# Decoder layer: the attention step's engine queues reordered, the next batch's first gate half computed at the step's end, the keys' sum on GpSimd

## What was changed

- TensorE: the first gate half of batch t+1 is computed at the end of step t, between the projection and the transposes of the second gate half, instead of after the scores of step t+1. The transposes of the first gate half come ahead of those of the probabilities.
- VectorE: the maxima of the first gate half come ahead of the score maxima. The norm statistics of batch t+2 move from the keys to either side of the weights. The keys' two products become one instruction of 256 columns.
- GpSimd: adds the two products (`kT`); the order of its norm work changes.
- ScalarE: the copy `wu` and the exponential of the first gate half come ahead of the exponential of the scores, and the copy `eT` of the first half ahead of the copy `pT`.

```diff
@@ GpSimd
+            def keys(b):
+                pool.wait_ge(k12_v, b + 1)
+                if not (isinstance(b, int) and b == 0):
+                    pool.wait_ge(s_mm, b)
+                pool.tensor_tensor(kT[:], k12[:, 0:P], k12[:, P:2 * P], ALU.add).then_inc(kT_p, 1)
+
             def attn_step(t, front=True, nxt=True, tail=True):
+                if nxt:
+                    pool.wait_ge(xn1_a, t + 2)
+                    scale_bias(var1_v, t + 2, mv1, ve1[:], rs1[:], nb1[:], xn1_a, rs1_p)
                 if front:
                     low_part(t + 1)
-                if nxt:
-                    scale_bias(var1_v, t + 2, mv1, ve1[:], rs1[:], nb1[:], xn1_a, rs1_p)
+                    keys(t + 1)
                 if tail:
                     scale_bias(var2_v, t - 1, mv2, ve2[:], rs2[:], nb2[:], xn2_a, rs2_p)
@@ ScalarE, step
-                if front and not tail:
-                    exp_gates(t, 0, True)
+                if tail:
+                    act.wait_ge(wt_mm, t)
+                    act.copy(wu[:].rearrange("p g t -> p (g t)"), ps4[:]).then_inc(wu_a, 1)
+                if front:
+                    exp_gates(t, 0, not tail)
+                if q:
+                    copy_qT(t - 2)
                 if front:
                     act.wait_ge(ssub_v, t + 1)
                     if tail:
                         act.wait_ge(pt_mm, t)
                     act.activation(prob[:], s_sub[:], ACT.Exp, scale=scale).then_inc(p_a, 1)
-                if tail:
-                    act.wait_ge(wt_mm, t)
-                    act.copy(wu[:].rearrange("p g t -> p (g t)"), ps4[:]).then_inc(wu_a, 1)
-                if q:
-                    copy_qT(t - 2)
-                if front and tail:
-                    exp_gates(t, 0, False)
...
                 if front:
-                    if tail:
-                        act.wait_ge(wt_mm, t)
-                    if gates_first:
-                        copy_eT(0, ps0)
+                    copy_eT(0, ps0)
                     act.wait_ge(pt_mm, t + 1)
                     if tail:
                         act.wait_ge(at_mm, t)
                     act.copy(pT[:], ps1[:]).then_inc(pT_a, 1)
-                    if not gates_first:
-                        copy_eT(0, ps0)
@@ VectorE
-            def keys(b, nxt=True):
-
-                if nxt:
-                    stats(b + 1, bn1)
+            def keys(b):
+
                 dve.wait_ge(kv_mm, b + 1)
-                if not (isinstance(b, int) and b == 0):
-                    dve.wait_ge(s_mm, b)
-                own.step(tt(k1[:], ps3[:, 0:P], cos[:], ALU.mult))
-                own.step(tt(k2[:], ps3[:, P:2 * P], sin[:], ALU.mult))
-                tt(kT[:], k1[:], k2[:], ALU.add).then_inc(kT_v, 1)
-                if nxt:
-                    moments(bn1, mv1, var1_v)
+                tt(k12[:], ps3[:, 0:2 * P], rope[:], ALU.mult).then_inc(k12_v, 1)
...
                 if front:
+                    subtract_max(ps0, H, g_max[:, 0, :], g_sub[:, 0, :], g_mm, 2 * t + 1,
+                                 None if first else ge_a, 2 * t - 1, gsub_v)
+                    subtract_max(ps1, 16, s_max[:], s_sub[:], s_mm, t + 1, None if first else p_a, t, ssub_v)
+                if nxt == 2:
+                    stats(t + 2, bn1)
                     if first:
-                        subtract_max(ps0, H, g_max[:, 0, :], g_sub[:, 0, :], g_mm, 2 * t + 1,
-                                     None if first else ge_a, 2 * t - 1, gsub_v)
-                    subtract_max(ps1, 16, s_max[:], s_sub[:], s_mm, t + 1, None if first else p_a, t, ssub_v)
-                    if not first:
-                        subtract_max(ps0, H, g_max[:, 0, :], g_sub[:, 0, :], g_mm, 2 * t + 1,
-                                     None if first else ge_a, 2 * t - 1, gsub_v)
+                        own.wait()
+                    dve.wait_ge(rs1_p, t + 2)
                 if tail:
                     weights(t)
+                if nxt == 2:
+                    moments(bn1, mv1, var1_v)
...
                 if nxt:
-                    keys(t + 1, nxt=nxt == 2)
+                    keys(t + 1)
@@ TensorE, step
-                if front and first:
-                    pe.wait_ge(xnlo_p, t + 1)
-                    gates(0, ps0)
                 if front:
-                    pe.wait_ge(kT_v, t + 1)
+                    pe.wait_ge(kT_p, t + 1)
...
-                if front and not first:
-                    pe.wait_ge(xnlo_p, t + 1)
-                    gates(0, ps0)
...
-                gates_first = first
                 if front:
-                    if gates_first:
-                        transpose_gates(0, ps0)
+                    transpose_gates(0, ps0)
                     pe.wait_ge(p_a, t + 1)
...
-                    if not gates_first:
-                        transpose_gates(0, ps0)
...
                 if tail:
                     project(t)
+                if nxt:
+                    pe.wait_ge(xnlo_p, t + 2)
+                    gates(t + 1, 0, ps0, False)
                 if front:
                     transpose_gates(1, ps2)
```

More of the change, by code:

```diff
@@ L37 @@
 RMS_EPS = 1e-6
-ATTN_DVE_STEPS = 15
+ATTN_DVE_STEPS = 13
 MIX_DVE_STEPS = 8
@@ L119, in decoder_layer @@
         ident, ident_b = sb("ident_s", [P, P]), sb("ident_b", [P, P], BF16)
-        cos, sin = sb("cos", [C, P]), sb("sin", [C, P])
+        rope = sb("rope", [C, 2 * P])
+        cos, sin = rope[:, 0:P], rope[:, P:2 * P]
         rep_b = sb("rep_b", [P, P], BF16)
@@ L142, in decoder_layer @@
         wg_hi, wg_lo = sb("wg_hi", [C, H * L], F32R), sb("wg_lo", [C, H * L], F32R)
-        k1, k2, kT = sb("k1", [C, P]), sb("k2", [C, P]), sb("kT", [C, P])
+        k12, kT = sb("k12", [C, 2 * P]), sb("kT", [C, P])
         vaug = sb("vaug", [P, VCOLS])
@@ L206, in decoder_layer @@
         xn1_a, xn2_a, xn3_a = sem("xn1_a"), sem("xn2_a"), sem("xn3_a")
-        kT_v, v_a, gsub_v, ssub_v, at_v, lat_v, wn_v, x1_v = (sem(n) for n in ("kT_v", "v_a", "gsub_v", "ssub_v", "at_v", "lat_v", "wn_v", "x1_v"))
+        k12_v, kT_p, v_a, gsub_v, ssub_v, at_v, lat_v, wn_v, x1_v = (sem(n) for n in ("k12_v", "kT_p", "v_a", "gsub_v", "ssub_v", "at_v", "lat_v", "wn_v", "x1_v"))
         kkv_v, gates_mm, gr_a, flog_a, m_v, em_a, rows_v, emT_mm, emT_v = (
@@ L295, in _ @@
             scale_bias(var1_v, 1, mv1, ve1[:], rs1[:], nb1[:], xn1_a, rs1_p)
+            keys(0)
             attn_step(0, tail=False)
@@ L401, in step @@
                 if front:
-                    act.wait_ge(kT_v, t + 1)
+                    act.wait_ge(k12_v, t + 1)
                     if tail:
@@ L419, in step @@
                     act.activation(prob[:], s_sub[:], ACT.Exp, scale=scale).then_inc(p_a, 1)
-                if tail:
-                    act.wait_ge(wt_mm, t)
-                    act.copy(wu[:].rearrange("p g t -> p (g t)"), ps4[:]).then_inc(wu_a, 1)
-                if q:
-                    copy_qT(t - 2)
-                if front and tail:
-                    exp_gates(t, 0, False)
                 def copy_eT(n, ps):
                     act.wait_ge(et_mm, 2 * t + n + 1)
+                    if tail and n == 0:
+                        act.wait_ge(wt_mm, t)
                     act.copy(eT[:, :, n * P:(n + 1) * P], ps[:].rearrange("p (h t) -> p h t", h=HP)).then_inc(eT_a, 1)
-                gates_first = not tail
                 if nxt:
@@ L717, in _ @@
             dve.wait_ge(attn_ld, 16 * len(attn_loads))
+            stats(1, bn1)
+            own.wait()
+            dve.wait_ge(rs1_p, 1)
+            moments(bn1, mv1, var1_v)
             keys(0)
@@ L961, in keys_values, with gates @@
                 mm(ps3[:, 2 * P:3 * P], xkT[:], wv[:], start=True, stop=True).then_inc(kv_mm, 1)
+            def gates(t, n, ps, first):
+                if not first:
+                    pe.wait_ge(eT_a, 2 * t - 1 + n)
+                for j in range(2):
+                    for i, (xp, wp_) in enumerate(((xn_hi, wg_hi), (xn_hi, wg_lo), (xn_lo, wg_hi))):
+                        ins = mm(ps[:, 512 * j:512 * j + 512], xp[:, n * P:(n + 1) * P], wp_[:, 512 * j:512 * j + 512],
+                                 start=(i == 0), stop=(i == 2))
+                ins.then_inc(g_mm, 1)
             keys_values(0)
             pe.wait_ge(wglo_v, 1)
+            pe.wait_ge(xnlo_p, 1)
+            gates(0, 0, ps0, True)
             def heads(t, later):
@@ L1040, in step @@
                 if front:
-                    gates(1, ps2)
+                    gates(t, 1, ps2, first)
                 if tail:
```

## What the kernel has to compute

```python
k = rope((x @ W_k.T).reshape(B, T, H, D));  v = (x @ W_v.T).reshape(B, T, H, D)
gates = softmax((x @ W_g.T).reshape(B, T, H, L) * scale, axis=-1)      # H=16, L=64
scores = where(causal, einsum('zhld,bhncd->bhnlc', q, kc) * scale, -inf)
probs = softmax(scores, axis=-1)
attn = einsum('bhnlc,bhncd->bhld', probs, vc)                          # chunks n of 128, summed
out = einsum('bhld,bthl->bthd', attn, gates).reshape(B, T, C) @ W_p.T
```

## Where the time went without the edit

| | before |
|---|---|
| median of 3 runs, us | 300.08 (299.67 to 300.78) |
| profiled execution: its time / its span, us | 300.39 / 298.6 |
| busy share PE / PEld / DVE / ACT / POOL | 90% / 74% / 68% / 49% / 35% |
| chain that ended last | PE 55%, issue 16%, DVE 15%, ACT 6%, POOL 4% |
| mean granted TensorE clock | 0.964 |

### Profiler output for the unedited kernel

How to read it: one execution, slowest core, us unless ns; L and a number is a source line. 1 busy time by engine, 2 the same in 40 slices (tenths; PEclk the granted TensorE clock), 3 DMA queues, 4 the chain that set the end, 5 groups by cost and what they waited for, 6 DMA issues and landing times.

```text
span 298.6 us, 6144 instructions
## 1 busy us (share of the span) xinstructions
PE 269.8 (90%) x2118; PEld 220.5 (74%) x2118; DVE 202.8 (68%) x521; ACT 147.4 (49%) x288; POOL 105.7 (35%) x175
## 2 busy tenths in 40 slices
PE   0688999999999998999997999788999999999992
PEld 0477878697786956877776677577878888888882
DVE  2795988898989894675459345453797566555754
ACT  2356867769596756455563536727322232232220
POOL 2201032131414090113555355651003545545352
PEclk9999999999999999799997759979999999999999
DMA  7992000000000000000000000000000010010101
GB/s 240 356 348 118 1 3 0 0 0 0 0 1 0 0 2 0 2 0 3 2 0 2 1 2 1 2 0 0 2 1 0 2 35 1 2 35 0 35 0 35
DMA packets 7988, 9.23 MB, mean 31 GB/s; under 512 B 800, under 2 KB 6176, under 8 KB 7840
## 3 DMA queue, kind: packets, MB, share of 16 engines
q1 hardware_dynamic: 7536, 8.57, 8.7%
q10 hardware_dynamic: 432, 0.39, 0.4%
HBM read 7.91 MB, written 1.05 MB: 30 GB/s over the span
## 4 chain that ended last, share of the span: by engine, by line
PE 55%; issue 16%; DVE 15%; ACT 6%; POOL 4%; DMA 1%; POOLq 0%; DVEq 0%; ACTq 0%; SPq 0%
PE ps L1212 17%; PE ps L1219 11%; PE ps L1131 4%; PE ps L1095 4%; PE ps L1108 3%; POOL rs L276 2%; PE ps L1145 2%; PE ps L1098 2%; PE ps L1077 1%; PE ps L1258 1%; PE ps L936 1%; DVE g_max L606 1%; DMA ident_s<-in_ident 1%; PE ps L938 1%; PE ps L1096 1%
## 5 line engine op out<-in xcount | busy, mean ns | idle before, releaser
L529 ACT ACTIVATE g_sub<-ps 128x512 f32<-128x512 f32 x40 | 23.9, 598 | 61.9 <-PE ps L1212 61.8
L338 POOL TENSOR_TENSOR g_exp<-g_exp 128x512 f32<-128x512 f32 x27 | 34.5, 1276 | 55.0 <-DVE g_exp L892 55.0
L810 DVE TENSOR_TENSOR g_sub<-ps,g_sub 128x512 f32<-128x512 f32 x40 | 27.5, 688 | 31.2 <-ACT g_sub L529 26.5
L1219 PEld LDWEIGHTS ps<-we_d_s,g_sub 128*128 128x128 f32 x320 | 41.3, 192 | 5.4 <-issue 1.2
L1219 PE MATMUL ps<-we_d_s,g_sub 128*128 128x128 f32 x320 | 42.6, 277 | 0.9 <-DVE g_sub L810 0.6
L388 ACT ACTIVATE xn<-x_res,nb,rs 128x128 f32<-128x128 f32 (+1 forms) x48 | 20.5, 485 | 15.6 <-POOL nb L277 15.6
L274 POOL TENSOR_TENSOR nb<-mv,minus 128x2 f32<-128x2 f32 x24 | 5.3, 221 | 61.6 <-DVE mv L564 52.3
L429 ACT COPY eT<-ps 128x1024 f32<-128x1024 f32 x16 | 16.3, 1019 | 15.6 <-PE ps L1056 15.6
L476 ACT ACTIVATE decay<-ps 128x384 f32<-128x384 f32 x32 | 15.8, 496 | 14.9 <-PE ps L1099 14.4
L892 DVE TENSOR_TENSOR g_exp<-ps,ctxT_s 128x512 f32<-128x512 f32 x32 | 21.8, 682 | 1.4 <-PE ps L1219 0.7
L1212 PE MATMUL ps<-x_hi,we_g_hi 128*128 (+1 forms) x40 | 19.4, 484 | 2.5 <-DVE g_sub L810 2.5
(11 more groups left out here) (207 smaller groups left out, 655.6 us busy)
## 6 DMA issues: line engine op xcount, KB each, us to landing
ctxT_s<-in_ctxT SPq DMA_DIRECT2D x1, 1024.0 KB, 8.5
out<-x_res SPq DMA_DIRECT2D x4, 256.0 KB, 2.3
x_res<-in_x SPq DMA_DIRECT2D x1, 896.0 KB, 6.4
we_g_s<-in_we_g SPq DMA_DIRECT2D x1, 640.0 KB, 5.2
we_u_s<-in_we_u SPq DMA_DIRECT2D x1, 640.0 KB, 6.3
we_d_s<-in_we_d SPq DMA_DIRECT2D x1, 640.0 KB, 7.4
wg<-in_wgT SPq DMA_DIRECT2D x1, 512.0 KB, 4.4
qblk_s<-in_qblk SPq DMA_DIRECT2D x1, 512.0 KB, 4.0
```

The costliest lines, as they stand in the source:

```text
L338: pool.tensor_tensor(acc[:], acc[:] if e > 1 else yw[0][:], yw[e % 2][:], ALU.add).then_inc(acc_p, 1)
L529: act.activation(si[par][:], halves(ps0, par), ACT.Silu).then_inc(si_a, 1)
L810: tt(hh[par][:], halves(ps1, par), si[par][:], ALU.mult).then_inc(hh_v, 1)
L1219: ins = mm(ps[:, m * P:(m + 1) * P], hh[e % 2][:, m * P:(m + 1) * P], we_d[:, e, :], start=(m == 0 and not add), stop=True, skip_group_che ...
```

## On the chip

Change in run time: +1.4%.

| | before | after |
|---|---|---|
| median, us | 300.43 (299.67 to 301.31, 4 runs) | 305.11 (304.47 to 306.06, 4 runs) |
| profiled execution: its time / its span, us | 300.39 / 298.6 | 305.32 / 303.5 |
| busy share PE / PEld / DVE / ACT / POOL | 90 / 74 / 68 / 49 / 35% | 89 / 73 / 66 / 48 / 36% |
| mean granted TensorE clock | 0.964 | 0.958 |

The change makes the kernel slower: ratio 1.0145, 95% interval 1.0105 to 1.0184, about 4.4 us. VectorE is busy for less (202.8 to 199.3 us), GpSimd for more (105.7 to 109.2), the others for the same within 1.3 us; what was lost is mostly waiting.

The account below looks back on a forecast made before the run. No engine alone but the queue order, a 12.86 us ring, was taken to bound the attention steps; likely +1.5 us over five loop steps less about 0.5 in the last gave about +1: 301.1 us, in 298.0 to 303.5.

Parts of the forecast that it names:

- That the time ends later, through ScalarE's order: ScalarE copies the first half of the transposed gates before the probabilities; sum about +1 us, slower given 0.37.
- the ring: Attention step, reciprocal to next reciprocal through VectorE, GpSimd, ScalarE and probability matmuls: 4.35 + 6.10 + 0.50 + 1.91 = 12.86 us.
- The term of a loop step: ScalarE's gate copy: about 0.9 us, 0.5 hidden, 0.4 added; five full steps +2.0 us at most, likelier +1.5.
- The last step: Final attention step: its gate rows can start earlier, giving back about 0.5 us.
- removing key work and the wait of 0.67 us on VectorE buys nothing: VectorE's queue: part of the key work and probably the wait before the weights go, but neither is in the ring.
- The rival named in the prediction: VectorE's shorter queue sets the step, at 12.3 us instead of 12.86; about 297 us, faster given 0.29.
- the score maxima's later place costs nothing by itself: VectorE's score maxima end about 7.6 us after the reciprocal, just when ScalarE is ready: neither gain nor loss.

Follow-up runs that it names:

- the keys part alone: Kernel before plus one 256-column key product on VectorE, its sum on GpSimd, norm statistics ahead of the weights: 299.94 us, ratio 0.9998.
- old softmax order: Changed kernel with the former order of VectorE's maxima, ScalarE's exponentials and copies, and TensorE's transposes; gate half stays at step's end: 308.13 us, ratio 1.0249.

## Review

### Why the prediction was right in direction and too small

The forecast was 301.1 us, in 298.0 to 303.5, with a chance of 0.37 for slower; the kernel takes 305.11 us, against 300.43 before, above the range.

**The main cause.** In the loop a step takes 13.40 us instead of 12.86, and its five steps cost 2.64 us, the largest part of the loss. The step is set by a ring: attention reciprocal on VectorE, residual and moments, GpSimd's scale, normalisation on ScalarE, everything in ScalarE's queue up to the copy of the transposed probabilities, probability matmuls, next reciprocal. From the normalisation on ScalarE works in it without a gap, and the new order puts one piece more into that stretch: the copy of the transposed gates (0.90 us), which now precedes that of the probabilities. The gates' exponential and the copies `wu` and `qT` lay in the stretch before, too, but behind the score exponential, where they filled the time in which TensorE transposed the probabilities. Now they precede it, and it starts 7.72 us after the reciprocal instead of 5.90. So the copy cannot simply be put back behind: a kernel with that undone got back only 0.14 us a step, because ScalarE then stood idle 0.69 us until the probabilities were transposed. That ScalarE's queue sets the step is shown by shortening: 0.42 us off the gates' exponential (with VectorE's part shortened as well) took 0.44 us off the step, while VectorE done 1.05 us earlier alone took nothing.

**That the time ends later, through ScalarE's order (predicted about +1 us, measured about +4.4):** the ring was right, its term too small, and the clock was put at nothing.

- *The term of a loop step.* I set a copy of 0.9 us against 0.5 us of slack, wrote +0.4 us a step at most, and then took less (1.5 us for five steps instead of 2.0). The traces give 0.86 us more of ScalarE's work between the normalisation and the end of `pT` (6.96 us against 6.10), 0.44 us of the 0.50 hidden, and 0.10 us that I did not have: the probability matmuls now start behind a wait and need 2.01 us to the reciprocal instead of 1.91. Sum 0.52 us a step, measured 0.53 (2.64 us for five). Half a microsecond of the miss is that I shaded an already worked-out sum down.
- *Step 1, which I left out of the sum:* +1.29 us. In the profiled execution TensorE ran there at half clock (below); two experiments with the same TensorE queue, the one with `pT` first and the one with VectorE's gate work halved, ran it at full clock and took 11.8 us, less than the 12.10 before. So the loss in this step is most likely the clock's; no trace has the changed kernel itself at full clock there.
- *The last step,* forecast to give 0.5 us back, cost 0.65. The forecast was not wrong in its direction: where the clock stayed full in this step, it took 21.94 us with the new orders (the gate half at the step's start) and 22.24 us with the keys part alone, 0.30 us less. Its gate rows start 0.30 us earlier against the reciprocal (7.61 against 7.91 us). But in the profiled executions of both kernels TensorE ran at half clock for some 3 us of it. Before, this cost 0.42 us (22.66 against 22.24), because at full clock the last tail's matmuls wait 0.97 us for VectorE there, which hides much of it; with the new orders only 0.20 us without work is left there, because the copy of the gates, again in front of that of the probabilities, puts the probability matmuls 0.60 us later, and the same fall cost 1.37 us (23.31 against 21.94). The kernels compared are not the same in every order, so this is a reading of the rows and no experiment.

The last tail's matmuls at full clock, with the keys part alone and then with the gate half at the step's start and all orders new:

```profile
124.32 1.07 PE L980 MATMUL ps<-eT,lat 128*32 128x256 f32 x16 [0.97 <-DVE lat L687]
```

```profile
127.58 1.07 PE L989 MATMUL ps<-eT,lat 128*32 128x256 f32 x16 [0.20 <-issue]
```

How much of the 4.4 us is the clock's can be estimated from the whole times. All four executions of the changed kernel had a mean granted clock of 0.955 to 0.959 and took 304.5 to 306.1 us. Of the 34 of the kernel before that count beside the experiments, nine were below 0.960 (0.954 to 0.959), and took 301.0 to 302.6 us, 301.8 in the mean. Against those the change costs about 3.4 us, so that about 1 us of the 4.4 is the lower clock. Whether the change makes the falls likelier stays open: of the five profiled kernels with the gate half at the step's end three had the fall in step 1, of the three without it none.

**That removing key work and the wait of 0.67 us on VectorE buys nothing:** right. With the keys part alone on the kernel before, the step stayed at 12.86 us, the kernel at 299.94 us (ratio 0.9998), and VectorE came to wait 0.87 us for the probability matmuls. The rival named in the prediction, a step of 12.3 us set by VectorE's queue, is refuted by the same run.

**That the score maxima's later place costs nothing by itself:** right, but narrowly. VectorE is ready 0.06 us before ScalarE asks, and being ready 1.05 us earlier gained nothing.

**What undoing the parts shows.** All these kernels have the keys part, which alone leaves the step at 12.86 us. With the gate half's matmuls put back at the step's start (ahead of the scores) and all orders new, 13.44 us a step; with the orders old and the gate half at the end, 13.84; with all of the change, 13.40. With the orders old, moving the gate half costs 0.98 us a step, because the scores then stand behind 1.4 us of gate matmuls and VectorE waits 1.29 us for them; the new orders take 0.44 us of that back. What the new orders cost with the gate half left after the scores, as it was before, no run shows.

The chain of waits after the change seems to blame the gate matmuls at the step's end: it runs from them over the second half's transposes and the copy `eT` to the normalisation. That is one of two arms that end together: GpSimd's scale is ready at the same moment (70.48 against 70.50 us), and with the gate matmuls moved away ScalarE waited 1.52 us for the scale. A chain shows one arm of a tie.

The Trainium skill, "VectorE: DVE Perf Modes", section "The TRN2 errata — SBUF-src ops pay a fixed extra latency per instruction", gives ScalarE 224 cycles plus one for each element of a row (perf-mode multiplier 1) at 1.2 GHz for operands in SBUF. By it, as an estimate, the gates' exponential takes 1.04 us for 1024 columns and 0.61 for 512. The traces agree within 0.03 us: 1.06 and 0.64 us.

### What to carry to other kernels

Find the ring that sets the loop's period by adding its pieces until they give the period exactly, and then judge a reordering by one question: how much work does it put into the ring's engine between entry and exit, and what still covers the other engines' replies. An engine at 75% of the step (ScalarE: 9.7 of 12.9 us) can set the pace, while taking work off a busier one (VectorE, 11.6 us) only turns into a wait. When a sum has been worked out from the rows, do not round it down; count the steps outside the loop with their own sums, and compare whole times at like granted clock.

### What the runs showed of the hardware that I had not expected

The same probability matmuls take longer after a wait. From the first one to the reciprocal it is 1.91 us where TensorE came to them without a pause (before, keys part alone, old softmax order) and 2.01 us where it had waited 0.21 to 0.38 us for the copy `pT` (after, and the four other experiments). The weight loads show a likely reason. Without a wait the first of them starts 0.11 us ahead of the first matmul; behind a wait both start together, since what is loaded is `pT` itself. Before (matmuls at 74.50) and after (matmuls at 77.65):

```profile
74.39 1.87 PEld L1077 LDWEIGHTS ps<-vaug,s_work 128*128 128x128 f32 x16
```

```profile
77.65 1.86 PEld L1072 LDWEIGHTS ps<-vaug,s_work 128*128 128x128 f32 x16 [0.54 <-ACT s_work L453]
```

TensorE's granted clock fell to half, 1.2 GHz, in step 1 of the profiled execution of the changed kernel, after a stretch (22 to 24 us) in which it had worked 1.1 of 2 us. In the windows view of this kernel:

```profile
26.00:28.00 2.00, 2.00 (x6) 1.62 (x6) 1.27 (x5) 0.00 (x0) 0.00 (x0) 0.50 0.01 3
28.00:30.00 2.00, 2.00 (x12) 1.54 (x13) 1.10 (x1) 0.10 (x1) 0.00 (x0) 0.72 0.03 8
```

The kernel with `pT` ahead, whose TensorE queue is the same and which also worked 1.1 us in those 2 us, kept the full clock there:

```profile
26.00:28.00 2.00, 2.00 (x15) 1.59 (x15) 1.74 (x5) 0.00 (x0) 0.00 (x0) 1.00 0.03 8
28.00:30.00 2.00, 2.00 (x34) 1.39 (x33) 1.97 (x3) 1.95 (x5) 0.00 (x0) 1.00 0.00 0
```

Its step 1 took 11.79 us, that of the changed kernel 13.39. The kernel before, that with the keys part alone and that with the gate half at the start had also worked 1.1 us in those 2 us and kept the full clock, so these 2 us do not tell the kernels apart. One profile of a kernel can hold such a stretch and another not; the loop steps, all at full clock, are the safer thing to compare.
